# A selective-scan kernel: dt matmuls emptied by copies before one wide Softplus, new slots for the front tasks, B copies ahead of the sums

### What is the reference?

```python
def step(h, ins):                       # per channel d (512) and state n (16)
    x_t, dt_t, B_t, C_t = ins
    dA = jnp.exp(dt_t[..., None] * A)
    h = dA * h + (dt_t * x_t)[..., None] * B_t[:, None, :]
    y = jnp.einsum('bdn,bn->bd', h, C_t)
    return (h, y)
...
xi, z = jnp.split(x @ in_W.T, 2, axis=-1)
xc = silu(causal_conv(xi, conv_w) + conv_b)          # 4 taps
x_dbl = xc @ xproj_W.T                               # dt rank 16, B 16, C 16
dt = softplus(x_dbl[..., :DT_RANK] @ dt_W.T + dt_b)
y = (selective_scan(xc, dt, Bm, Cm, A, Dp)) * silu(z)
return y @ out_W.T                                   # forward and backward, then proj_W, +x, layernorm
...
# then 8 experts, top 2 by router (sqrt(softplus(logits))), plus a shared one; +x, layernorm
```

### What does the change do?

The four dt products are each emptied by a plain copy instead of a Softplus, and one Softplus over 128x2048 follows (SP); dt goes to memory in one transfer of 1 MB instead of four. The dt products no longer stand together in slot 25 but in slots 24, 25, 28 and 29. The x and conv tasks stand two slots apart instead of two and three, z0 and z1 come at slots 17 and 18, z2 and z3 ahead of the w tasks, which move from 29 to 35 to 36 to 44. The expert tasks are spread over more slots. At each group the B copy stands ahead of the sum of two groups before. The loads of the next front weights are issued ahead of the dtx stores.

```diff
--- before.py
+++ after.py
@@ -54,31 +54,33 @@
 
 
 PE_SLOTS = table(
-    (0, "x0"), (3, "c0"), (5, "x1"), (8, "c1"), (10, "x2"), (13, "c2"), (15, "x3"), (18, "c3"), (23, "xp"),
-    (25, "dt0"), (25, "dt1"), (25, "dt2"), (25, "dt3"), (29, "w0"), (31, "w1"), (33, "w2"), (35, "w3"),
-    (37, "z0"), (38, "z1"), (39, "z2"), (40, "z3"))
-EMPTIED_BY = {"x": "X", "c": "V", "z": "Z", "d": "L"}
-PROJ_PE = {7: 0, 9: 1, 11: 2, 13: 3}
-PROJ_ACT = {12: 0, 14: 1, 16: 2, 18: 3}
+    (0, "x0"), (3, "c0"), (5, "x1"), (7, "c1"), (9, "x2"), (11, "c2"), (13, "x3"), (15, "c3"), (17, "z0"), (18, "z1"),
+    (20, "xp"), (24, "dt0"), (25, "dt1"), (28, "dt2"), (29, "dt3"), (32, "z2"), (33, "z3"),
+    (36, "w0"), (40, "w1"), (41, "w2"), (44, "w3"))
+EMPTIED_BY = {"x": "X", "c": "V", "z": "Z", "d": "D"}
+PROJ_PE = {8: 0, 10: 1, 12: 2, 14: 3}
+PROJ_ACT = {11: 0, 13: 1, 15: 2, 17: 3}
 ACT_SLOTS = table(
-    (5, "X0"), (8, "V0"), (10, "X1"), (13, "V1"), (15, "X2"), (18, "V2"), (20, "X3"), (23, "V3"), (24, "SX"),
-    (27, "XP"), (31, "L0"), (31, "L1"), (31, "L2"), (31, "L3"), (41, "Z0"), (42, "Z1"), (43, "Z2"), (44, "Z3"),
+    (3, "X0"), (6, "V0"), (8, "X1"), (10, "V1"), (12, "X2"), (14, "V2"), (16, "X3"), (18, "V3"), (19, "Z0"), (20, "Z1"),
+    (20, "SX"), (24, "XP"), (27, "D0"), (28, "D1"), (31, "D2"), (32, "D3"), (33, "SP"), (34, "Z2"), (36, "Z3"),
     (46, "SZ"))
-DVE_SLOTS = table((31, "dx0"), (33, "dx1"), (35, "dx2"), (37, "dx3"))
+DVE_SLOTS = table((37, "dx0"), (41, "dx1"), (43, "dx2"), (45, "dx3"))
 GATE_SLOTS = {5: 3, 21: 0, 37: 1, 53: 2}
 GATE_AT = {3: 1, 0: 2, 1: 3, 2: 4}
 POOL_SLOTS = table(
-    (3, "hs0"), (8, "hl2"), (8, "hs1"), (13, "hl3"), (13, "hs2"), (18, "hs3"), (51, "hl0"), (51, "hl1"))
-
-MOE_PE = table((17, "tr"), (19, "lg"), *[(s, f"up{g}") for g, s in enumerate((21, 24, 27, 30, 32))], (34, "ct"),
-               *[(s, f"cb{g}") for g, s in enumerate((44, 46, 48, 50))], *[(53 + k, f"dn{k}") for k in range(5)])
-MOE_ACT = table((17, "n0"), (17, "n1"), (22, "xt"), (26, "h0"), (26, "h1"), (29, "h2"), (29, "h3"), (31, "sp"), (32, "h4"), (32, "h5"),
-                (35, "h6"), (35, "h7"), (37, "h8"), (39, "ct"), (46, "SH"), (STEPS + 2, "n2"), (STEPS + 2, "n3"))
+    (3, "hs0"), (7, "hl2"), (7, "hs1"), (11, "hl3"), (11, "hs2"), (15, "hs3"), (51, "hl0"), (51, "hl1"))
+
+MOE_PE = table((16, "tr"), (20, "lg"), *[(s, f"up{g}") for g, s in enumerate((21, 24, 28, 32, 36))], (40, "ct"),
+               *[(s, f"cb{g}") for g, s in enumerate((44, 48, 49, 52))],
+               *[(s, f"dn{k}") for k, s in enumerate((53, 54, 56, 57, 58))])
+MOE_ACT = table((17, "n0"), (17, "n1"), (20, "xt"), (26, "h0"), (26, "h1"), (29, "h2"), (29, "h3"), (32, "h4"), (32, "h5"),
+                (33, "sp"), (35, "h6"), (35, "h7"), (38, "h8"), (43, "ct"), (46, "SH"), (STEPS + 2, "n2"), (STEPS + 2, "n3"))
 MOE_DVE = table((9, "b0"), (9, "b1"), (9, "v0"), (9, "v1"), (21, "lg"), (22, "q1"),
                 (22, "q2"), (23, "q3"), (24, "q4"), (25, "q5"), (26, "q6"), (28, "q7"),
-                *[(s, f"m{g}") for g, s in enumerate((46, 48, 50, 52))], (60, "s2"),
+                *[(s, f"m{g}") for g, s in enumerate((47, 49, 51, 53))], (60, "s2"),
                 (60, "b2"), (60, "b3"), (61, "v2"), (61, "v3"))
-MOE_POOL = table((3, "a1"), (5, "a2"), (9, "g1"), (9, "e1"), (9, "r1"), (9, "k1"), (31, "p1"), (33, "p2"), (61, "g2"), (61, "e2"), (61, "r2"), (61, "k2"))
+MOE_POOL = table((3, "a1"), (5, "a2"), (9, "g1"), (9, "e1"), (9, "r1"), (9, "k1"), (33, "p1"), (33, "p2"),
+                 (61, "g2"), (61, "e2"), (61, "r2"), (61, "k2"))
 
 
 def places(slots):
@@ -207,7 +209,7 @@
         s_xload, s_fw, s_crow = sem("s_xload"), sem("s_fw"), sem("s_crow")
         s_b, s_b_ps = sem("s_b"), sem("s_b_ps")
         s_c = [sem(f"s_c{q}") for q in range(4)]
-        s_kept = [sem(f"s_kept{i}") for i in range(NT)]
+        s_kept_dt, s_kept = sem("s_kept_dt"), [sem(f"s_kept{i}") for i in range(NT)]
         s_dt_s = [sem("s_dt_s0"), sem("s_dt_s1")]
         s_dtx_s = [sem("s_dtx_s0"), sem("s_dtx_s1")]
         s_w1, s_w2l = sem("s_w1"), sem("s_w2l")
@@ -221,8 +223,8 @@
                id(s_staged): NT, id(s_pe): len(PE_AT), id(s_act): len(ACT_AT), id(s_dve): len(DVE_AT),
                id(s_pool): len(POOL_AT), id(s_xload): 16, id(s_fw): 16, id(s_crow): 16, id(s_b): 16,
                id(s_store[0]): 32, id(s_store[1]): 32, id(s_w1): 16, id(s_w2l): 16}
-        PER.update({id(x): 16 for x in s_c})
-        PER.update({id(x): 32 for x in (*s_kept, *s_dt_s, *s_dtx_s)})
+        PER.update({id(x): 16 for x in (*s_c, s_kept_dt, *s_kept)})
+        PER.update({id(x): 32 for x in (*s_dt_s, *s_dtx_s)})
         for x in (set0, set1):
             PER.update({id(x.m_pe): len(MPE_AT), id(x.m_act): len(MACT_AT), id(x.m_dve): len(MDVE_AT),
                         id(x.m_pool): len(MPOOL_AT), id(x.s_mload): 48, id(x.s_out): 16})
@@ -307,8 +309,8 @@
                 sp.sem_inc(q, 64)
             for q in (s_b, *s_c, s_xload, s_fw, s_crow):
                 sp.sem_inc(q, 16)
-            for q in s_kept:
-                sp.sem_inc(q, 32)
+            for q in (s_kept_dt, *s_kept):
+                sp.sem_inc(q, 16)
             for q in (*s_dt_s, *s_dtx_s):
                 sp.sem_inc(q, 64)
             for q in (s_w1, s_w2l):
@@ -337,10 +339,10 @@
                 src = a["bc"][win.nd, NST + q:2 * NST:4, :]
                 sp.dma_start(c_rows[:, q, :], src.unsqueeze(0).broadcast_to([SUB, 4, T])).then_inc(s_c[q], 16)
 
-            def keep_dt(win, i):
-
-                sp.wait_ge(s_act, win.at(s_act, ACT_AT[f"L{i}"]))
-                sp.dma_start(a["dt_d"][win.nd, i], dt[:, i, :]).then_inc(s_kept[i], 16)
+            def keep_dt(win):
+
+                sp.wait_ge(s_act, win.at(s_act, ACT_AT["SP"]))
+                sp.dma_start(a["dt_d"][win.nd].rearrange("i p t -> p i t"), dt[:, :, :]).then_inc(s_kept_dt, 16)
 
             def keep_dtx(win, i):
                 sp.wait_ge(s_dve, win.at(s_dve, DVE_AT[f"dx{i}"]))
@@ -348,7 +350,8 @@
 
             def load_spread(win, i, off):
 
-                sp.wait_ge(s_kept[i], win.at(s_kept[i], 32, off - 1))
+                sp.wait_ge(s_kept_dt, win.at(s_kept_dt, 16, off - 1))
+                sp.wait_ge(s_kept[i], win.at(s_kept[i], 16, off - 1))
                 used, which = (i - 2, off) if i >= 2 else (i + 2, off - 1)
                 sp.wait_ge(s_scan, win.at(s_scan, NST * (used + 1), which))
                 e = win.d if off == 0 else win.nd
@@ -370,8 +373,7 @@
             w0 = Window(None, 1)
             put_rows(w0)
             load_b(w0)
-            for i in range(NT):
-                keep_dt(w0, i)
+            keep_dt(w0)
             for i in range(NT):
                 keep_dtx(w0, i)
                 if i == 0:
@@ -436,16 +438,16 @@
                 if not win.last:
                     put_rows(win)
                     load_b(win)
-                    for i in range(NT):
-                        keep_dt(win, i)
+                    keep_dt(win)
                 load_spread(win, 3, 0)
                 if not win.last:
-                    for i in range(NT):
-                        keep_dtx(win, i)
+                    load_front(win)
+                    keep_dtx(win, 0)
                 if experts:
                     load_w2(win)
                 if not win.last:
-                    load_front(win)
+                    for i in range(1, NT):
+                        keep_dtx(win, i)
                     load_spread(win, 0, 1)
                     for q in range(2):
                         load_c(win, q)
@@ -498,16 +500,20 @@
                     act.wait_ge(s_act, win.at(s_act, ACT_AT["Z3"]))
                     v = zs[:, nd, :, :].rearrange("p a t -> p (a t)")
                     op = nc.scalar.activation(v, v, ACT.Silu)
+                elif name == "SP":
+                    act.wait_ge(s_act, win.at(s_act, ACT_AT["D3"]))
+                    v = dt[:, :, :].rearrange("p a t -> p (a t)")
+                    op = nc.scalar.activation(v, v, ACT.Softplus)
                 elif name == "XP":
                     act.wait_ge(s_pe, win.at(s_pe, PE_AT["xp"]))
                     act.wait_ge(s_crow, win.at(s_crow, 16, -1))
                     op = nc.scalar.copy(rows[0:XPM, :], fb[0:XPM, :])
                 else:
                     kind, i = name[0], int(name[1])
-                    if kind == "L":
+                    if kind == "D":
                         act.wait_ge(s_pe, win.at(s_pe, PE_AT[f"dt{i}"]))
-                        act.wait_ge(s_kept[i], win.at(s_kept[i], 32, -1))
-                        op = nc.scalar.activation(dt[:, i, :], fb[:, :], ACT.Softplus)
+                        act.wait_ge(s_kept[i], win.at(s_kept[i], 16, -1))
+                        op = nc.scalar.copy(dt[:, i, :], fb[:, :])
                     elif kind == "X":
                         act.wait_ge(s_pe, win.at(s_pe, PE_AT[f"x{i}"]))
                         off = 0 if i >= 2 else -1
@@ -620,7 +626,7 @@
```

(12 more changed lines are left out.)

### What did one profiled run look like?

One profiled execution on the slowest core, in us unless ns is written; L12 is line 12 of the kernel. 1 busy time (PEld: TensorE's weight loads), 2 busy tenths in 40 slices (PEclk: granted clock), 3 DMA queues, 4 the chain that ended last, 5 costly groups with the idle time before them and its releaser, 6 DMA issues.

```text
span 5061.7 us, 42296 instructions
## 1 busy us (share of the span) xinstructions
PE 4105.2 (81%) x12818; PEld 1763.9 (35%) x12818; DVE 3695.5 (73%) x4072; ACT 2463.5 (49%) x4057; POOL 3815.0 (75%) x1674
## 2 busy tenths in 40 slices
PE   6777777778888888888888888888888888877576
PEld 2222222223333333333333333333333333333455
DVE  2878888888778787777877778787777877878111
ACT  2555555555455455545545554554555455454121
POOL 1888888888888877788887778887777878878111
PEclk8888888888888888888888888888888888887677
DMA  3333333333333333333333333333333333331100
GB/s 130 125 121 118 118 125 124 126 131 139 115 139 123 144 133 117 145 115 137 125 141 135 114 141 123 137 121 140 139 114 133 129 125 129 138 145 51 51 17 21
DMA packets 170970, 606.48 MB, mean 120 GB/s; under 512 B 18267, under 2 KB 68453, under 8 KB 123126
## 3 DMA queue, kind: packets, MB, share of 16 engines
q1 hardware_dynamic: 170742, 603.78, 32.9%
HBM read 508.81 MB, written 94.90 MB: 119 GB/s over the span
## 4 chain that ended last, share of the span: by engine, by line
PE 50%; DVE 15%; issue 12%; POOL 11%; ACT 10%; DMA 1%; DVEq 0%; SPq 0%; POOLq 0%; ACTq 0%
PE fb L964 10%; PE fb L973 9%; DVE h L873 7%; POOL p L724 7%; PE y L1073 6%; PE mb L988 5%; PE b_ps L1061 5%; PE fb L950 4%; DVE u_vec L854 3%; POOL u_pool L713 3%; PE mb L1021 3%; PE mb L1051 2%; DVE dt L780 1%; ACT da_pool L589 1%; DVE small L825 1%
## 5 line engine op out<-in xcount | busy, mean ns | idle before, releaser
L724 POOL TENSOR_TENSOR p<-h,c_rows 128x2048 f32<-128x2048 f32 x512 | 2316.8, 4525 | 774.9 <-DVE h L873 453.8
L873 DVE TENSOR_TENSOR_SCAN h<-da_vec,state,u_vec 128x512 f32<-128x512 f32 x1024 | 1310.3, 1280 | 143.1 <-POOL p L724 16.7
L873 DVE TENSOR_TENSOR_SCAN h<-da_pool,state,u_pool 128x512 f32<-128x512 f32 x1024 | 1264.0, 1264 | 164.1 <-ACT da_pool L589 164.1
L713 POOL TENSOR_TENSOR u_pool<-spread,b_rows 128x1024 f32<-128x1024 f32 x512 | 1208.7, 2361 | 32.0 <-DMA spread<-dtx_d 32.0
L589 ACT ACTIVATE da_pool<-spread,a_neg 128x512 f32<-128x512 f32 x1024 | 698.0, 682 | 617.2 <-DVE h L873 616.5
L854 DVE TENSOR_TENSOR u_vec<-b_ps,spread 128x512 f32<-128x512 f32 x1024 | 706.2, 690 | 258.0 <-PE b_ps L1061 191.4
L589 ACT ACTIVATE da_vec<-spread,a_neg 128x512 f32<-128x512 f32 x1024 | 722.3, 716 | 126.5 <-DVE h L873 122.8
L1073 PE MATMUL y<-p,fold 128*32 128x512 f32 x4112 | 642.5, 702 | 141.3 <-POOL p L724 141.3
L973 PE MATMUL fb<-x_t,fw 128*128 128x512 f32 x1024 | 565.7, 680 | 141.9 <-DVE dt L780 52.3
L1061 PE MATMUL b_ps<-b_rows,ident 128*128 128x512 f32 x1024 | 654.9, 725 | 0.0
L964 PE MATMUL fb<-xi,fw 128*128 128x512 f32 x1024 | 513.3, 648 | 92.8 <-ACT xi L515 92.8
(11 more groups left out here) (134 smaller groups left out, 3796.6 us busy)
## 6 DMA issues: line engine op xcount, KB each, us to landing
spread<-dt_d SPq DMA_DIRECT2D x128, 1024.0 KB, 5.2
spread<-dtx_d SPq DMA_DIRECT2D x128, 1024.0 KB, 7.2
fw<-in_fw SPq DMA_DIRECT2D x33, 2048.0 KB, 8.2
wbuf<-in_w SPq DMA_DIRECT2D x49, 1152.0 KB, 6.3
b_rows<-bc SPq DMA_DIRECT2D x32, 1024.0 KB, 5.1
dt_d<-dt SPq DMA_DIRECT2D x128, 256.0 KB, 2.0
dtx_d<-dt SPq DMA_DIRECT2D x128, 256.0 KB, 2.0
c_rows<-bc SPq DMA_DIRECT2D x128, 256.0 KB, 3.6
```

The lines of the kernel that those rows point to most:

```text
L713: nc.gpsimd.tensor_tensor(u_pool[:, at:at + 2, :], dtx_s[:, i % 2, 2:4, :], b_rows[:, e, q:q + 1, :].broadcast_to([P, 2, T]), ALU.mult).th ...
L724: nc.gpsimd.tensor_tensor(p[:, to:to + 4, :], h[:, at:at + 4, :], c_rows[:, q:q + 1, :].broadcast_to([P, 4, T]), ALU.mult).then_inc(s_mul, 1)
L873: nc.vector.tensor_tensor_scan(h[:, s % RING, :], da, u, state[:, win.d, s:s + 1], ALU.mult, ALU.add).then_inc(s_scan, 1)
```

### How long did it take before?

| | |
|---|---|
| time, median of 3 runs | 5064.73 us (5060.77 to 5067.78) |
| the profiled execution, its time and span | 5063.52 us, span 5061.7 us |
| mean granted TensorE clock | 0.843 |
| PE busy | 4105.2 us (81%) |
| POOL busy | 3815.0 us (75%) |
| DVE busy | 3695.5 us (73%) |
| ACT busy | 2463.5 us (49%) |
| chain that ended last, by engine | PE 50%, DVE 15%, issue 12%, POOL 11%, ACT 10% |
| one z product of four matmul passes, in that chain | 1.73 us at one place, 3.06 and 3.79 us at others |

### What happened to the run time?

The kernel now needs 3.9% less time.

The kernel after takes 4867.09 us in the median of 4 runs (4864.52 to 4867.3), before 5064.7 us: ratio 0.9609, 95% interval 0.9592 to 0.9626, 197.6 us less.

What follows compares the result with a forecast made beforehand. No engine was taken as full: waiting front tasks in PE's and ACT's in-order queues stop work behind them. 4.5 + 3 + 2 - 2 = 7.5 us a window, times 32 is 240, giving about 4830 us, range 4700 to 5010.

Steps and rivals of the forecast that it cites:

- the dt stretch: Steps around the dt products: of 9.1 us lost by DVE in each window, about 4.5 would be taken back.
- the stretch of w and z: Steps with the w and z tasks: spreading w, z and expert parts takes back about 3 of 11.3 us lost.
- the B term: At each group, B copies ahead of sums free DVE from a 6.7 us wait, about 2 us a window uncovered.
- the three terms: The forecast's savings in each window: 4.5 us around dt, 3 around w and z, 2 from the B order.
- the early steps: Slots 0 to 18, PE already busy 41.71 of 46.0 us: z0 and z1 add 2 x 1.73, costing about 2.
- the dt matmuls would come nearer to their short figure: dt products on PE: matmuls, 1056 ns in the median against 587 at best, should approach the short time.
- The way to a slower kernel that I had named: Closer x and conv slots make ACT wait for PE; about 5130 us; chance of slower by over 0.2%: 0.10.
- the wide Softplus replaces nothing: On ACT: four copies cost the same 4 x 0.6 us as before; the wide Softplus adds near 2, waited for once.
- All windows alike: Whole kernel: the net 7.5 us a window was multiplied by 32 to 240 us; head and tail stay.

### Why was the prediction right, and which of its terms were off?

**The main cause.** The kernel went from 5064.7 to 4867.1 us above all because the four dt products no longer stand in one slot. In the kernel before they passed through one PSUM bank with ACT and PE waiting for each other, 2.75 us a round, and both engines work their queues in order. In the window looked at ACT made no Exp for 11.6 us, POOL waited 9.31 us for a sum that stood behind the products on PE, and DVE waited 9.01 us for the first transfer of xc (w0), which stood behind them on PE as well. Putting just the four products and their copies back into one slot each, with all else of the change kept, gave 5143.3 us: 276.2 us more, against the 197.6 that the whole change saved. The steps around the products (24 to 35) take 35.6 us before, 24.8 after, and 33.4 with them in one slot, where DVE is idle for 9.13 us again although the transfers keep their later slots. So the gain does not come without the spread. Whether the spread alone, in the kernel before, would bring it was not run, and the two things that go back with it, the round trips and PE's wait of 6.19 us for the first copy, were not separated.

**Direction and size.** I forecast a saving of 7.5 us in each of 32 windows, 4830 us; it was 6.4 us a window, 4867.1 us, inside the range of 4700 to 5010. That the sum came so near is partly luck. In the windows with an expert unit the dt stretch and the stretch of w and z, in which the B term lies as well, gained 17.5 us, where the three terms made 9.5; the early steps, with 1.2 us more in steps 52 to 63 and 0.2 less in steps 0 to 11, cost 9.5, where the term was 2. The two errors, 8.0 and 7.5 us, cancelled almost wholly.

**The dt stretch: 4.5 us forecast, 10.8 measured in the windows with an expert unit.** I took back only half of the time that DVE lost there. In the window looked at, DVE was idle for 9.75 us of these steps before and for 0.74 after; the rest is work of DVE that left these steps (26.05 to 24.16 us). The forecast missed that the lost time was nearly all one wait, DVE's 9.01 us for w0, and that it would go as a whole: in the kernel after the round trips are gone, and w0 and its product stand in slots 36 and 37. That the dt matmuls would come nearer to their short figure was right, 1.12 us in place of 2.07 for two passes, and the granted clock of these steps rose from 0.81 to 0.93. But this is not what shortened them: with a Softplus of its own behind each product the clock is 0.80, and the steps take 25.0 us all the same.

**The stretch of w and z: 3 us forecast, 6.7 measured** (38.2 to 31.5 us for steps 36 to 51). Part is the order of B copies and sums: turned back, these steps take 33.5 us. The rest was not taken apart.

**B copies ahead of the sums: 2 us a window forecast.** Alone on the kernel before it saved 67.9 us, 2.1 a window; taken out of the kernel after it cost 89.5 us, 2.8 a window. This term held on the kernel before and was 0.8 us too small in the new slots; there it is no term of its own but lies within the stretches from step 36 on (2.0 us in steps 36 to 51, 1.2 in 52 to 63).

**The early steps: a cost of 2 us forecast, 8.5 measured** (28.6 to 37.1 us for steps 12 to 23). This is the step that failed: I priced z0 and z1 by PE's busy time. In the trace ACT waits 2.70 and 1.45 us for the two z products, the wide Silu with a table load ahead of it and one behind follows at once, and a scan waits 5.75 us for its Exp. With z0 and z1 moved behind the dt products that wait is 2.35 us, the steps take 30.9 us, steps 24 to 35 take 4.0 us more, and the kernel takes 4809.9 us, 57.2 us less than with the change as it was made. So of the 8.5 us, 6.2 hang on z0 and z1; 3.4 of them are this one wait. Moving them takes both their PE time and ACT's waits out of these steps, so the run does not divide the rest between the two. The way to a slower kernel that I had named was that the closer x and conv slots make ACT wait for PE in the stretch that PE fills. ACT's waits there are real, but most of the loss came with z0 and z1; the other 2.3 us (30.9 against 28.6) come with the closer x, conv and projection slots, which no run took alone, and the loss did not turn the sign.

**The copies and the wide Softplus, after which the change is named.** I wrote that the wide Softplus replaces nothing, and left the copies without a term of their own. In the old slots the two save 39.4 us. In the new slots four single Softplus in their place, with 5.8 more table loads a window (125 + 189 against 32 + 96, over 32), take 4882.7 us, 15.6 us more. So the trade is worth 0.3% there, and the gain does not need it: where an expert unit runs, 5.7 us a window more on ACT did not show at all (140.0 against 139.9 us). The Trainium skill, in "ScalarE: Activation LUTs", section "What ACT_TABLE_LOAD costs", puts every switch at about 2.66 us, a load of 1283 ns and a drain of 1380. The traces agree with the load, 1283 ns; but from the end of the last Exp (2314.83) to the start of the wide Softplus (2316.14) pass 1.31 us, so here no drain comes on top, and the measurement decides.

**All windows alike.** I multiplied by 32. The 24 windows with an expert unit gained 8.0 us, those without one 3.6, and the first one lost 7.4 (127.2 to 134.6 us).

### What carries over to other kernels?

With in-order queues and one PSUM bank between two engines, look first for several produce-and-empty pairs in one slot: each cost a full round trip on both engines here, 2.75 us, and everything behind them on either queue paid. Look also for the engine that is stopped in the end, which can be a third one: here it was DVE, waiting for a transfer that stood behind the pairs. Spread the pairs so that each engine has other work between its halves. Fusing the functions behind them was a much smaller matter, 15.6 us against 276.2: the extra table loads cost 0.1 us a window where an expert unit ran, and 2.6 us where none did. Price a task moved into a full stretch by what it makes its consumer's queue wait for, above all when a long activation stands right behind it, and not by its own busy time.

### What did the runs show of the hardware that was not expected?

Nearly six more table loads a window, 186 more over the run at 1283 ns each, changed the time of the windows with an expert unit by 0.1 us. The dt product of two passes of 17x512 took 2.07 us in the stretches that began with PE standing still for 3.77 or 6.19 us, and 1.12 us in the kernel after where PE had other work between the products; 1.12 to 2.07 goes with the granted clock's two levels of 2.4 and 1.2 GHz (the clock was 0.50 of full speed from 2534 to 2542 us in the kernel before). With a Softplus of its own behind each product, the last one took 2.07 us after PE had been idle for only 0.50 us right ahead of it, and the stretch of 25.0 us grew no longer by that. The one store of dt of 1 MB takes 5.0 us to land where each of 256 KB took 2.0, and DVE did not wait for it, as the products dx stand four slots after the Softplus. With copies and wide Softplus in the old slots, where dx stands in the same slot as the Softplus, DVE waited 60.1 us for the stores of dt in the eight windows without an expert unit.
